# Graph network kernel, third layer: one 97-column matmul per group for the summing, and both message subtractions on GpSimd in every second block

**Trace summary.** The page is one execution under the profiler, slowest core; times in us unless marked ns, Lnnn a source line. Parts: engine busy times, 40 slices in busy tenths (PEclk is TensorE's granted clock), DMA queues, the critical chain, the costliest instruction groups (busy, mean ns, idle before and its releaser), DMA issues.

```text
span 7342.6 us, 282016 instructions
## 1 busy us (share of the span) xinstructions
PE 5781.3 (79%) x120824; PEld 5394.6 (73%) x120824; DVE 6665.9 (91%) x7361; ACT 3274.1 (45%) x4321; POOL 4301.7 (59%) x4075
## 2 busy tenths in 40 slices
PE   5777777588888756666767665999999959999997
PEld 4666666577777656666666665899999959999997
DVE  8999999899999789889989995999999989999996
ACT  2333333244444245555555552888898900000000
POOL 5777777777777777777777760444444412222221
PEclk8888888899999778888888886999999979999997
DMA  7995111466676367777777762888888836666662
GB/s 140 185 179 96 27 26 27 121 176 175 176 176 176 94 195 212 209 204 211 210 205 212 207 203 72 280 273 276 274 276 272 262 130 198 198 199 196 200 195 86
DMA packets 1202254, 1327.19 MB, mean 181 GB/s; under 512 B 658739, under 2 KB 948339, under 8 KB 1201269
## 3 DMA queue, kind: packets, MB, share of 16 engines
q1 hardware_dynamic: 846161, 753.26, 37.4%
q10 hardware_dynamic: 252322, 510.54, 23.9%
q0 software_dynamic: 103168, 54.68, 3.2%
HBM read 917.60 MB, written 400.43 MB: 180 GB/s over the span
## 4 chain that ended last, share of the span: by engine, by line
POOL 38%; issue 23%; DVE 19%; DMA 7%; PE 6%; ACT 3%; SPq 2%; DVEq 2%; ACTq 0%; POOLq 0%
POOL slot_table L701 37%; DMA slot_table<-recs,idx_now 4%; PE banks L1629 3%; DVE hot_d L1092 3%; DVE msg L1138 3%; DVE agg L1001 3%; DVE msg L1144 3%; DVE hot_d L981 2%; DVE msg L1085 2%; SPq L448 2%; DVEq L1008 1%; PE banks L1515 1%; DMA source_marks<-near_now 1%; PE banks L1640 1%; ACT near_now L1380 1%
## 5 line engine op out<-in xcount | busy, mean ns | idle before, releaser
L701 POOL DMA_INDIRECT slot_table<-recs,idx_now x3224 | 3273.2, 1015 | 1016.0 <-issue 939.8
L1580 PE MATMUL banks<-hot_d,msg 128*96 128x256 bf16 x15288 | 2191.6, 297 | 740.7 <-DVE msg L1064 515.6
L1580 PEld LDWEIGHTS banks<-hot_d,msg 128*96 128x96 bf16 x15288 | 1821.6, 132 | 898.2 <-DVE msg L1064 553.5
L712 POOL TENSOR_TENSOR msg<-msg 128x448 f32<-128x448 f32 x728 | 965.6, 1326 | 1887.1 <-DVE msg L1144 1020.4
L981 DVE TENSOR_TENSOR hot_d<-lodl,banks 128x2560 bf16<-128x2560 bf16 (+1 forms) x884 | 1485.5, 1680 | 0.0
L1411 ACT CAST agg<-agg 128x3584 fp8e4<-128x3584 bf16 x364 | 1149.7, 3179 | 169.9 <-DMA target_marks<-agg 114.2
L1380 ACT CAST near_now<-hot_t 128x1792 fp8e4<-128x1792 bf16 x364 | 613.4, 1685 | 714.7 <-DMA source_marks<-near_now 587.0
L1629 PE MATMUL banks<-x_win,agg 128*128 128x32 bf16 x30576 | 825.7, 177 | 87.0 <-DVE agg L1001 53.6
L1629 PEld LDWEIGHTS banks<-x_win,agg 128*128 128x128 bf16 x30576 | 793.2, 96 | 95.9 <-issue 95.2
L992 DVE TENSOR_TENSOR hot_t<-lo_bc,banks 128x1280 bf16<-128x1280 bf16 (+1 forms) x884 | 806.3, 912 | 9.6 <-DMA lo_bc<-row_table 9.5
L1349 ACT CAST msg<-banks 128x480 bf16<-128x480 f32 (+1 forms) x1040 | 522.1, 554 | 629.8 <-PE banks L1580 593.6
(11 more groups left out here) (185 smaller groups left out, 8068.0 us busy)
## 6 DMA issues: line engine op xcount, KB each, us to landing
lo_bc<-row_table ACTq DMA_DIRECT2D x364, 448.0 KB
dl_bc<-row_table SPq DMA_DIRECT2D x364, 448.0 KB, 5.1
target_marks<-agg SPq DMA_DIRECT2D x364, 448.0 KB, 3.4
dl_bc<-target_marks SPq DMA_DIRECT2D x364, 448.0 KB, 4.3
lo_bc<-row_table ACTq DMA_DIRECT2D x468, 320.0 KB
slot_table<-zeros SPq DMA_DIRECT2D x52, 1617.0 KB, 10.4
rec_in<-slot_table ACTq DMA_DIRECT2D x364, 231.0 KB
source_marks<-near_now ACTq DMA_DIRECT2D x364, 224.0 KB
```

The source lines that it names most:

```text
L701: pool.indirect_dma_start(out=slot_dram[c.number], out_offset=bass.IndirectOffsetOnAxis(ap=idx_now[:, c.slot, g:g + 1], axis=0), in_=recs[ ...
L712: pool.tensor_tensor(msg3[:, n % ring, :, at + D:at + 2 * D], msg3[:, n % ring, :, at:at + D], top3[:, n % ring, :, at:at + D], ALU.subtra ...
L1580: mm = t.matmul(banks[0:3 * D, 6 + blk.par, 0:WIN], rows[:, g, :], hot[:, blk.slot, g // 2, :, g % 2], start=(blk.b == 0 and g == 0), stop ...
```

**Timings so far.**

| what | value |
|---|---|
| time, median of 3 runs | 7335.82 us (7334.39 to 7339.23) |
| time of the profiled execution | 7344.4 us |
| its span | 7342.6 us |
| mean granted TensorE clock | 0.893 |
| TensorE busy | 5781.3 us (79%) |
| VectorE busy | 6665.9 us (91%) |
| ScalarE busy | 3274.1 us (45%) |
| GpSimd busy | 4301.7 us (59%) |
| 5000 to 5100 us (third layer): PE, DVE, ACT, POOL busy of 100 us | 96.26, 97.88, 91.97, 49.21 |
| the same stretch: granted clock, DMA engines' busy share | 1.00, 0.86 |
| target_marks store, issue to landing, median | 3.4 us |

**Reference program.**

```python
def _L2_gnn_ref(x, rows, cols, vals, weight):      # rows = src, cols = dst, vals = edge_weight
    gathered = x[cols] * vals[:, None]
    z = jax.ops.segment_sum(gathered, rows, num_segments=x.shape[0])
    return z @ weight
...
x = _layernorm(x + _L2_gnn_ref(x, src, dst, edge_weight, L2_gnn_weight), axis=-1)
x = _layernorm(x + _L3_gnn_ref(x, edge_index, ...), axis=-1)   # needs the out-degree of each node
```

**Modification.** A group's three parts and the ones lie next to each other in msg3, 97 columns. One matmul per group now multiplies all 97 by the marks, into three PSUM banks per pass (five groups of 97 columns in a bank), two sets of banks by turns. The three sums are added by VectorE when the pass is closed. For the room in PSUM, the gathered rows have two banks instead of four, and the gather of block n+2 waits for the product of block n. In the odd blocks GpSimd makes both subtractions, one after the other.

```diff
@@ -22,6 +22,7 @@
 SBG = 10
 SBPC = -(-HB // SBG)
 ROWS = P * HB
+WIDE = 3 * 32 + 1
 REC = D + 1
 WIN = 256
 YA = D + 1
@@ -325,6 +326,7 @@
         logits_made, gated = sem("logits_made"), sem("gated")
         nodes_zeroed, sums_cleared = sem("nodes_zeroed"), sem("sums_cleared")
         win_in = chunk_in[0] + [sem(f"win_in{r}") for r in range(2, RING)]
+        odd_made = sem("odd_made")
         weights_in, pass_kept = sem("weights_in"), hot_t_made[3]
 
         turned = {q: sem(f"turned{q}") for q in (0, 1, 3)}
@@ -706,6 +708,18 @@
                 scatter_chunk(Chunk(number // 2, number % 2), 4 if number == NCH - 1 else len(SPANS) + 1)
             wait_scattered(pool, NCH)
 
+            def make_parts(n):
+                rest = msg3[:, n % RING, :, D + 1:2 * D + 1]
+                if n % 2:
+                    pool.wait_ge(taken[2], n + RING)
+                    pool.tensor_tensor(rest, msg3[:, n % RING, :, 0:D], top3[:, n % RING, :, 0:D], ALU.subtract
+                                       ).then_inc(odd_made, 1)
+                    pool.wait_ge(odd_made, (n + 1) // 2)
+                else:
+                    pool.wait_ge(rest_made[2], n // 2 + 1)
+                pool.tensor_tensor(msg3[:, n % RING, :, 2 * D + 1:3 * D + 1], rest,
+                                   top3[:, n % RING, :, D + 1:2 * D + 1], ALU.subtract).then_inc(msg_made[2], 1)
+
             def make_last(q, at, ring):
                 for n in range(BLOCKS):
                     pool.wait_ge(rest_made[q], n + 1)
@@ -713,7 +727,8 @@
                                        top3[:, n % ring, :, at:at + D], ALU.subtract).then_inc(msg_made[q], 1)
 
             def fast():
-                make_last(2, D + 1, RING)
+                for n in range(BLOCKS):
+                    make_parts(n)
                 for slot in (0, 1):
                     pool.wait_ge(far_out[slot], 16 + 16 * (BLOCKS // 2))
                 pool.wait_ge(deg_made, 1)
@@ -1074,13 +1089,15 @@
                     dve.wait_ge(gathered[2], blk.number + 3)
                     if blk.number >= RING:
                         dve.wait_ge(summed[2], blk.number - RING + 3)
-                    v.tensor_tensor(msg3[:, blk.number % RING, :, 0:D], banks[:, blk.number % RING, 0:BG * D].rearrange(
+                    v.tensor_tensor(msg3[:, blk.number % RING, :, 0:D], banks[:, blk.number % 2, 0:BG * D].rearrange(
                         "p (g f) -> p g f", f=D),
                         w_all[:, blk.chunk, blk.h0:blk.h0 + BG].unsqueeze(2).to_broadcast([P, BG, D]),
                         ALU.mult).then_inc(taken[2], 1)
 
                 def subtract_first(blk):
                     r = blk.number % RING
+                    if blk.number % RING % 2:
+                        return
                     dve.wait_ge(taken[2], blk.number + RING)
                     v.tensor_tensor(msg3[:, r, :, D + 1:2 * D + 1], msg3[:, r, :, 0:D], top3[:, r, :, 0:D],
                                     ALU.subtract).then_inc(rest_made[2], 1)
@@ -1095,8 +1112,17 @@
 
                 def keep_pass(b):
                     dve.wait_ge(summed[2], NCH * (b + 1) + 2)
-                    v.tensor_copy(target_sums[:, BG * b:BG * (b + 1), :], banks[:, 4 + b % 2, 0:BG * REC].rearrange(
-                        "p (g f) -> p g f", f=REC)).then_inc(pass_kept, 1)
+                    sums = [(slice(BG * b + 5 * j, min(BG * b + 5 * j + 5, BG * b + BG)),
+                             banks[:, 2 + 3 * (b % 2) + j, 0:min(5, BG - 5 * j) * WIDE].rearrange(
+                                 "p (g f) -> p g f", f=WIDE)) for j in range(3)]
+                    for rows, bank in sums:
+                        v.tensor_copy(target_sums[:, rows, :], bank[:, :, 0:D + 1])
+                    for first in (D + 1, 2 * D + 1):
+                        dve.drain()
+                        for rows, bank in sums:
+                            last = v.tensor_tensor(target_sums[:, rows, 0:D], target_sums[:, rows, 0:D],
+                                                   bank[:, :, first:first + D], ALU.add)
+                    last.then_inc(pass_kept, 1)
 
                 make_hot_td(nth(0))
                 make_hot_td(nth(1))
@@ -1626,7 +1652,7 @@
                     for g in range(BG):
                         for k in (0, 1):
                             for q in range(3):
-                                mm = t.matmul(banks[:, r, D * g:D * g + D], hot_td[:, r, k, g * P:(g + 1) * P],
+                                mm = t.matmul(banks[:, r % 2, D * g:D * g + D], hot_td[:, r, k, g * P:(g + 1) * P],
                                               x_win[:, r, k, q * D:(q + 1) * D], start=(k == 0 and q == 0),
                                               stop=(k == 1 and q == 2))
                     mm.then_inc(gathered[2], 1)
@@ -1635,17 +1661,19 @@
                     pe.wait_ge(hot_d_made[2], n + 1)
                     pe.wait_ge(msg_made[2], n + 1)
                     for g in range(BG):
-                        at = REC * g
-                        for first, end, cols in ((0, D + 1, D + 1), (D + 1, 2 * D + 1, D), (2 * D + 1, 3 * D + 1, D)):
-                            mm = t.matmul(banks[:, bank, at:at + cols], hot_s[r][:, g // 2, :, g % 2],
-                                          top3[:, r, g, first:end], start=False, stop=False, skip_group_check=True)
+                        at = WIDE * (g % 5)
+                        mm = t.matmul(banks[:, bank + g // 5, at:at + WIDE], hot_s[r][:, g // 2, :, g % 2],
+                                      top3[:, r, g, 0:WIDE], start=False, stop=False, skip_group_check=True)
                     mm.then_inc(summed[2], 1)
 
                 def start_pass(b):
                     if b >= 2:
                         pe.wait_ge(pass_kept, b - 1)
-                    mm = t.matmul(banks[:, 4 + b % 2, 0:BG * REC], null[0:1, 0:P], null[0:1, 0:BG * REC], start=True,
-                                  stop=False, skip_group_check=True)
+                    for j in range(3):
+                        for first, end in ((0, BG * REC), (BG * REC, 5 * WIDE)):
+                            mm = t.matmul(banks[:, 2 + 3 * (b % 2) + j, first:end], null[0:1, 0:P],
+                                          null[0:1, 0:end - first], start=(first == 0), stop=False,
+                                          skip_group_check=True)
                     if b == 0:
                         mm.then_inc(summed[2], 2)
 
@@ -1656,9 +1684,9 @@
                         n = NCH * b + RING * i + r
                         if not last or r < RING - 2:
                             past, ahead = divmod(r + 2, RING)
-                            pe.wait_ge(taken[2], n + 2)
+                            pe.wait_ge(taken[2], n + RING)
                             gather(n + 2, turns * b + i + past, ahead)
-                        scatter(n, r, 4 + b % 2)
+                        scatter(n, r, 2 + 3 * (b % 2))
 
                 gather(0, 0, 0)
                 gather(1, 1 // RING, 1)
```

**Effect.** Change in run time: +1.5%.

The changed kernel takes 7448.16 us (median of 8 runs, 7442.43 to 7455.45), the kernel before 7336.09 (10 runs). The ratio is 1.0152, with a 95% interval of 1.0142 to 1.0163: 112 us more, where 55 less were forecast. The loss is all in the third layer. From the first product of that layer (VectorE's multiplication by the edge weights) to the last it took 1282.5 us before and 1394.9 after in the profiled execution of each kernel, so 363 steps of 3.53 us on average became steps of 3.84; the difference is 112.4 us.

What follows compares the result with a forecast made beforehand. VectorE and TensorE were taken as full; once thinned, ScalarE's cast with its store would bound at about 3.3 us a block. Gains of 40 and 25 us, less about 10 for closing passes, made 55: 7281 us, range 7235 to 7350.

Steps and rivals of the forecast that it cites:

- VectorE is the engine that is full: Third layer, steady stretch: VectorE hardly rests in a block of 3.41 us, and TensorE is about as full.
- Fourteen matmuls of 97 columns: TensorE's scatter, third layer: they replace 42 of 32 or 33 columns, 0.65 us instead of 1.23; TensorE about 2.9.
- VectorE's bf16 operations hold GpSimd back: Third layer, odd blocks: GpSimd's pair of subtractions may take 3.4 to 4 us; VectorE falls to about 3.14 a block.
- the sum: Whole forecast: 40 us from the ScalarE floor, 25 from TensorE's room, about 10 lost closing passes; 55 us gained.
- The rival: Third layer: GpSimd's three subtractions per two blocks set 3.7 us a block, some 7400 us; slower overall had 0.17.
- TensorE's scatter does not wait for an odd block's pair: Third layer: the pair starts after the product, more than 5 us before its scatter is due; no wait expected.
- The floor is ScalarE's cast with its store: Third layer: cast of 3.18 us and target_marks store landing after 3.4, two slots, set about 3.3 us a block.
- The 40 us: Third layer, 364 blocks: gain of 0.11 us a block, from 3.41 to about 3.3.
- The 25 us on top: Third layer: TensorE's room wins back 25 of the 46 us that VectorE's product waits for the gather.
- The granted clock may fall on a thinner TensorE: TensorE: clock, near 1.00, falls as its work thins, giving some 7400 us; slower overall had 0.17.

**Why the prediction was wrong.**

The main cause: GpSimd's two subtractions of an odd block now get in ahead of VectorE's bf16 mark operations, and VectorE, which is the full engine, stands until they are nearly through. VectorE makes two sets of marks in each block: a pair of operations for the gather (hot_td) and one operation for the summing (hot_s). The first subtraction gets in between the two operations of a hot_td pair, which grows from 1.27 to 2.09 us; the second starts 0.33 us before hot_s, which grows from 1.08 to 1.82 us. Over the layer that is 603.9 - 482.8 = 121 us more for hot_td and 526.7 - 393.6 = 133 us for hot_s, 254 in all. Against them stand 112 us for the subtractions that VectorE no longer makes; closing the passes costs 13 us more. The rows of successive operations overlap a little, so these groups add up only roughly. Measured as a whole, VectorE was busy 1229.6 us between the first product and the end of the last one before and 1378.1 after, 148 more, and it stood idle 36 us less, mostly because its waits for the gather fell from 51.5 to 17.4. The difference is the 112 us that the kernel lost. With GpSimd's two subtractions put into the old kernel and nothing else, the time rose by 1.78%; with the 97-column matmul alone it fell by 0.28%.

Point by point:

- *VectorE is the engine that is full, with TensorE close behind.* Right: between 4700 and 5800 us VectorE was busy 96% of the time before and 99% after, TensorE 95% before.
- *Fourteen matmuls of 97 columns take about 0.65 us instead of 1.23.* Near: their rows show 0.84, and that holds the 0.21 that a single one takes. With this half alone TensorE's busy time fell from 3.34 to 2.99 us a block (2.9 was forecast), and the kernel ran 0.28% faster.
- *VectorE's bf16 operations hold GpSimd back, so the pair of subtractions takes 3.4 to 4 us on GpSimd, and VectorE, rid of one subtraction in two blocks, falls to 3.14 us a block.* This is the step that failed. The first half was read correctly from the profile before (1.72 us beside hot_s, 0.94 beside float32 work). But the sum put what GpSimd's subtractions cost VectorE at nothing, and gave no reason. The runs showed the opposite split: the pair took 2.5 us on GpSimd (1.31 and 1.20), and VectorE paid 0.82 + 0.74 = 1.56 us for it, so that a block took 3.84 us on average, against 3.53 before. In the kernel before the subtraction began 0.15 to 0.16 us after hot_s in every block of the timeline from 5300 to 5324 us, so GpSimd was the one that stood. The change starts subtractions ahead of mark operations, and the same collision is charged to the full engine: about 0.8 us of each subtraction's 0.94, twice in two blocks. The kernel before has a small sign of it. Where the last 0.35 us of a subtraction ran under a hot_td pair, the pair took 1.42 us instead of 1.27:

```profile
5309.13 1.27 DVE L1001 TENSOR_SCALAR agg<-dl_bc,part_col 128x1792 bf16<-128x1792 bf16 x2
...
5311.02 1.72 POOL L712 TENSOR_TENSOR msg<-msg 128x448 f32<-128x448 f32 x1 [1.93 <-DVE msg L1085]
...
5312.39 1.42 DVE L1001 TENSOR_SCALAR agg<-dl_bc,part_col 128x1792 bf16<-128x1792 bf16 x2
```

- *The rival: GpSimd starves until its three subtractions set 3.7 us a block, some 7400 us.* It pointed the right way, with 7448 measured, but it named the wrong engine: GpSimd was busy 55% of the layer, and no scatter of weight waited for it, 1.8 us in all.
- *TensorE's scatter does not wait for an odd block's pair.* Right, and no help: VectorE lost its time inside its own operations, without any semaphore wait.
- *The floor is ScalarE's cast with its store, 3.3 us a block, so 40 us to be had and 25 from TensorE's room.* The mechanism was right, the size off. With no subtraction at all in the odd blocks the chain of waits lay on that cycle for 93% of a stretch, but a block took 3.46 us on average. The sum used the median landing of 3.4 us; by difference 3.75 us are left for the store and what lies around it, and single landings took up to 5.54. The 40 us were also counted from the 3.41 us of a steady block, while the mean step before was 3.53. The 25 us on top was no separate gain either, since that floor is under both engines: with the 97-column matmul alone the wait for the gather fell by 40 us and the kernel's time by 23. Even with these subtractions free the kernel was faster only by 0.35%, 26 us, half of the forecast.
- *The granted clock may fall on a thinner TensorE.* As a mean between 4700 and 5800 us it fell from 0.98 to 0.90, where 1.00 is the 2.4 GHz level. It is not the cause of the loss: all that TensorE can cost VectorE is a wait for the gather, 17.4 us over the layer and less than before. Nor does it come from the thinner TensorE: with the 97-column matmul alone the clock stayed at 0.98, and with GpSimd's subtractions alone, TensorE's work unchanged, it was 0.90 too.

The Trainium skill, "SBUF — State Buffer", section "Who interferes with whom", says of the ports that VectorE and GpSimd share that whoever issues first has them for the whole instruction and the other "fully blocks", and it counts among the operations concerned a tensor_scalar in a two-port mode and, against a GpSimd operation that reads SBUF, a tensor_tensor with both inputs in SBUF. The trace agrees on who stands: hot_s (a tensor_tensor) takes 1.82 against 1.08 us by the order alone, and one hot_td operation (a tensor_scalar) 1.36 against 0.68. It differs on "the whole instruction". With the subtraction 0.10, 0.42 and 0.81 us ahead, the hot_td pair lost 0.65, 0.32 and 0 us, so VectorE was held until about 0.75 us after the start of a subtraction whose row lasts 0.93. The runs show that the later one stands; that the ports are the reason is not shown by them.

The order was put to the test with a kernel that delays GpSimd's pair behind hot_td, so that hot_s comes first. With the same work on every engine it took 1.0039 times the kernel before, against 1.0152. Hot_s was back at 1.08 us, and only the hot_td pair still paid, at about 1.95 us in most odd blocks.

**What to carry to other kernels.**

Before moving work from a full VectorE to GpSimd, look in the timeline at which of the two starts first in each overlap: a slow GpSimd operation beside a normal VectorE one shows a collision that the idle engine pays today, and an earlier start hands the bill to the full engine. Work of 0.94 us on GpSimd is then worth moving only for more than the 0.8 us that VectorE may stand for it; here one subtraction of 0.61 us was saved for 1.56. Where the order can be chosen, let the full engine start first. And find the next floor as a cycle with all its parts (cast, issue, landing, signal) before counting a gain down to it.

**What the runs showed of the hardware.**

- Of a GpSimd subtraction and a bf16 mark operation of VectorE the later one stands, inside its own row: no idle time and no semaphore shows it. The signs are the mean of a group (hot_s 1081 to 1447 ns at the same shape and count) and a median that jumps (1.08 to 1.81 us).
- Order sets who pays. A start of VectorE 0.16 us ahead gives hot_s 1.08 us and the subtraction 1.72; a start of GpSimd 0.33 us ahead gives hot_s 1.82.
- The head start sets how much. A subtraction that started 0.10, 0.42 or 0.81 us before a hot_td pair made it 1.92, 1.59 or 1.27 us long.
- Two operations of VectorE back to back leave a gap for GpSimd: a subtraction that started 0.30 us into a hot_td pair went in between, and the pair took 2.09 us.
- The float32 product, which reads PSUM, was not stretched by a subtraction beside it: 0.61 to 0.63 us in all these kernels.
- Halves of a change can be multiplied here: 1.0178 by 0.9972 gives 1.0150, measured 1.0152.
